# Score banks, maxima banks, and the begin and epilogue of the attention in a fused language-model layer

**Profile.** One profiled execution on the slowest core, in us unless ns is written; L12 is line 12 of the kernel. 1 busy time (PEld: TensorE's weight loads), 2 busy tenths in 40 slices (PEclk: granted clock), 3 DMA queues, 4 the chain that ended last, 5 costly groups with the idle time before them and its releaser, 6 DMA issues. The chain is left out here.

```text
span 780.8 us, 16072 instructions
## 1 busy us (share of the span) xinstructions
PE 637.9 (82%) x5679; PEld 430.2 (55%) x5680; DVE 453.8 (58%) x855; ACT 348.7 (45%) x650; POOL 377.7 (48%) x420
## 2 busy tenths in 40 slices
PE   0869899987677878788788774079999999999995
PEld 0436465655444444455454343067777777777774
DVE  2387789777754875857556126954444444444442
ACT  1443755672265465564755435623333333333331
POOL 2461521332827566493666003654555555555552
PEclk9989999998889999999989787589999999999999
DMA  4570000002010100040020033721222222222232
GB/s 125 179 268 1 1 2 2 1 2 74 22 55 2 53 24 3 7 131 1 2 83 4 26 95 95 148 74 28 42 45 42 41 40 40 41 40 40 40 43 25
DMA packets 32611, 38.83 MB, mean 50 GB/s; under 512 B 8256, under 2 KB 26448, under 8 KB 32560
## 3 DMA queue, kind: packets, MB, share of 16 engines
q1 hardware_dynamic: 23056, 25.78, 10.9%
q0 software_dynamic: 9504, 12.35, 9.3%
HBM read 28.59 MB, written 9.45 MB: 49 GB/s over the span
## 5 line engine op out<-in xcount | busy, mean ns | idle before, releaser
L1928 PE MATMUL psum<-w_gate_up,scratch 128*128 x936 | 146.2, 313 | 1.1 <-DVE scratch L1978 1.0
L1928 PEld LDWEIGHTS psum<-w_gate_up,scratch 128*128 128x128 f16 x936 | 90.3, 98 | 47.8 <-issue 2.1
L1512 DVE TENSOR_REDUCE scratch<-psum 128x2 f16<-128x768 f32 (+3 forms) x88 | 93.8, 1126 | 34.1 <-PE psum L1233 33.9
L1086 ACT ACTIVATE scratch<-psum 128x1024 f32<-128x1024 f32 (+1 forms) x96 | 85.2, 887 | 44.7 <-PE psum L1260 44.3
L1905 PE MATMUL psum<-scratch 128*128 x663 | 78.8, 273 | 2.2 <-DVE scratch L2006 2.2
L1858 POOL DMA_INDIRECT scratch<-weights,pick x39 | 37.0, 949 | 86.9 <-DVE scratch L1988 86.3
L1997 DVE SCALAR_TENSOR_TENSOR scratch<-psum,scratch 128x352 f32<-128x352 f32 x78 | 40.9, 525 | 62.6 <-ACT scratch L1961 62.6
L1961 ACT ACTIVATE scratch<-psum 128x352 f32<-128x352 f32 x78 | 36.1, 463 | 89.4 <-PE psum L1928 89.4
L1882 POOL DMA_INDIRECT out_y<-scratch,target x39 | 63.2, 1621 | 17.7 <-issue 11.3
L1905 PEld LDWEIGHTS psum<-scratch 128*128 128x128 f16 x663 | 64.7, 98 | 9.8 <-issue 2.5
L967 POOL TENSOR_TENSOR scratch<-scratch 128x256 f32<-128x256 f32 x32 | 23.2, 726 | 88.4 <-DVE scratch L1502 88.4
(11 more groups left out here) (234 smaller groups left out, 1268.2 us busy)
## 6 DMA issues: line engine op xcount, KB each, us to landing
w_gate_up<-in_wg SPq DMA_DIRECT2D x16, 352.0 KB, 8.2
w_gate_up<-in_wu SPq DMA_DIRECT2D x16, 352.0 KB, 4.4
n<-in_wd SPq DMA_DIRECT2D x40, 128.0 KB, 2.3
tokens<-n SPq DMA_DIRECT2D x4, 512.0 KB, 3.3
out_y<-h SPq DMA_DIRECT2D x4, 512.0 KB, 4.3
n<-in_wd SPq DMA_DIRECT2D x16, 64.0 KB, 2.4
scratch<-tokens,source POOLq DMA_INDIRECT x39, 2.8
scratch<-weights,pick POOLq DMA_INDIRECT x39, 2.3
```

Source lines behind the costliest of these rows:

```text
L1086: eng.activation(pT[:, g // 2 % 2, 2 * i:2 * i + 2, 0:w], ps[:, slot:slot + 2, 0:w], ACT.Exp)\
L1512: eng.tensor_reduce(mxn[:, :, a0:a0 + n, t], of_heads, AX.X, ALU.max, negate=True).then_inc(sem["mx"], 1)
L1928: m = eng.matmul(ps[:, 2 * u + which, 0:HH], xT[:, r, a, k, :], w[:, bass.ds(e * KC + k, 1), b, u * HH:(u + 1) * HH] .rearrange("p a n -> ...
```

**Old kernel.**

| | before |
|---|---|
| median of the runs, us | 777.66 |
| profiled execution, us | 782.55 |
| its span, us | 780.8 |
| PE busy | 637.9 us, 82% |
| DVE busy | 453.8 us, 58% |
| ACT busy | 348.7 us, 45% |
| POOL busy | 377.7 us, 48% |

**Reference program.**

```python
h = table[tokens] + bias
h = h + gated_linear_attention(layernorm(h))
x = layernorm(h)
n1 = rmsnorm(x, g1)
q, k, v = n1 @ wq, n1 @ wk, n1 @ wv          # 16 heads of 16
q, k = rope(q), rope(k)
att = softmax(where(causal, -inf, q @ k.T / 4)) @ v
g = x + att @ wo
n2 = rmsnorm(g, g2)
logits = n2 @ w_router                        # 8 experts, the 2 best are used
y = g + moe(n2, logits, wg, wu, wd)
out = h + y
```

**Patch.** The fp16 halves of the attention's weights and the first sequence's transposed, split activations are computed at the end of the linear attention. In the turns, score pieces alternate between banks 0, 1 and 5, 6, and a score piece waits for the exponentials of the piece two before it. The fills of maxima, and the projections, have banks 3 and 4 alone; a fill waits for the maxima of the fill before. The router of the sequence before the last, and the copy of the last turn's last outputs, change their places.

```diff
+def attention_inputs(s):
+    ar = Arena(s.scratch, s.scratch_words)
+    return ar, ar.take(KC, 2, T, dtype=F16), ar.take(KC, 2, 3 * D, dtype=F16)
...
                 o.after(eng.tensor_scalar(s.wqkv[:, k, 0:D], s.wqkv[:, k, 0:D], g1, QKV_SCALE * HD ** -0.5,
                                           ALU.mult, ALU.mult))
-                o.after(eng.tensor_scalar(s.wqkv[:, k, D:3 * D], s.wqkv[:, k, D:3 * D], g1, QKV_SCALE,
-                                          ALU.mult, ALU.mult))
+                eng.tensor_scalar(s.wqkv[:, k, D:3 * D], s.wqkv[:, k, D:3 * D], g1, QKV_SCALE,
+                                  ALU.mult, ALU.mult).then_inc(sem["fold"], 1)
+        def weight_low(k):
+            eng.wait_ge(sem["w16h"], k + 1)
+            eng.tensor_tensor(w16[:, k, 1, :], s.wqkv[:, k, :], w16[:, k, 0, :], ALU.subtract).then_inc(sem["w16"], 1)
...
                 fold_g1()
             if p + 2 == B:
                 low_half(4 * p + 4)
+                weight_low(0)
+                weight_low(1)
         first_factors(1)
...
             eng.activation(halves[:, 0, :], raw, ACT.Copy).then_inc(sem["whi"], 1)
+        def weight_high(k):
+            eng.wait_ge(sem["fold"], KC)
+            eng.wait_ge(sem["gp"], B * KC)
+            eng.activation(w16[:, k, 0, :], s.wqkv[:, k, :], ACT.Copy).then_inc(sem["w16h"], 1)
+        def n1_out(k):
+            eng.wait_ge(sem["n1Tp"], k + 1)
+            eng.activation(n1T[:, k, 0, :], ps[:, N1 + k, :], ACT.Copy).then_inc(sem["n1T"], 1)
         def results_out(b):
...
                 high_half(4 * p + 3)
             if p + 2 == B:
                 high_half(4 * p + 4)
+                for k in range(KC):
+                    weight_high(k)
         log_squares(B - 1)
         one_over_rms(B - 1)
+        for k in range(KC):
+            n1_out(k)
     @block.tensor
...
             elif b + 2 == B:
                 eng.wait_ge(sem["sg"], B * KC)
             eng.matmul(ps[:, msq_bank(b, k), :], c("headmean"), ogT_of(b)[:, k, :], start=True, stop=True).then_inc(sem["msp"], 1)
+        def n1_up(k):
+            for t in range(TT):
+                if k == 0:
+                    eng.wait_ge(sem["n1"], t + 1)
+                m = eng.transpose(ps[:, N1 + k, t * P:(t + 1) * P], s.n2[:, t, k * P:(k + 1) * P], c("ident"))
+            m.then_inc(sem["n1Tp"], 1)
...
             if pre:
                 scores(p + 1, 0)
                 keys_up(p + 1)
-        keep_busy(eng, s, 2, 6)
+        n1_up(0)
+        n1_up(1)
         last_outputs(0)
...
             eng.wait_ge(sem["dve"], o.n)
             eng.wait_ge(sem["rn1"], 1)
             for t in range(TT):
-                o.after(eng.tensor_scalar(s.n2[:, t, :], s.h[:, t, :], s.mv[:, 0, t, 0:1], s.rn[:, 0, 1, t:t + 1],
-                                          ALU.subtract, ALU.mult))
+                eng.tensor_scalar(s.n2[:, t, :], s.h[:, t, :], s.mv[:, 0, t, 0:1], s.rn[:, 0, 1, t:t + 1],
+                                  ALU.subtract, ALU.mult).then_inc(sem["n1"], 1)
+        def n1_low(k):
+            eng.wait_ge(sem["n1T"], k + 1)
+            eng.tensor_tensor(n1T[:, k, 1, :], ps[:, N1 + k, :], n1T[:, k, 0, :], ALU.subtract).then_inc(sem["n1L"], 1)
         moments(0)
...
             if pre:
                 gate(p + 1, 0)
                 gate(p + 1, 1)
+        n1_low(0)
+        n1_low(1)
         add_outputs(B - 1, 0)
         add_outputs(B - 1, 1)
...
-    ar = Arena(s.scratch, s.scratch_words)
+    ar, n1T, w16 = attention_inputs(s)
     raw = Arena(s.wqkv[:, :, :].rearrange("p k n -> p (k n)"), KC * 3 * D)
     heads = raw.take(TT, D)
-    n1T = ar.take(KC, 2, T, dtype=F16)
-    w16 = ar.take(KC, 2, 3 * D, dtype=F16)
...
     ps, c = s.psum, s.const
-    S_SLOTS, S_BANK, OUT, M_SLOTS, M_BANK, TAIL = 1, 0, 2, 2, 3, 7
+    S_BANK, OUT, M_BANK, TAIL = 0, 2, 3, 7
...
-    project_bank = lambda w, t: (S_BANK, S_BANK + 1, OUT, S_BANK if w else M_BANK + 3)[t] if w < 2 else M_BANK + t
+    project_bank = lambda w, t: (S_BANK, S_BANK + 1, OUT, S_BANK if w else M_BANK + 3)[t] if w < 2 else M_BANK + t % 2
+    score_bank = lambda u, p: S_BANK if p % 2 == 0 else M_BANK + 2
+    maxima_bank = lambda v, i: M_BANK + (2 * (i % 2) if v == 0 else 0)
...
                     tail_out("nT", (u - 3) // 2, 0)
             if has_after(u):
                 values_out(u + 2, TT - 1)
+            if u == U - 1:
+                quad_out(2 * U - 1)
             if routing_turn(u):
                 tail_out("nT", (u - 3) // 2, 1)
-        for k in range(KC):
-            eng.activation(w16[:, k, 0, :], s.wqkv[:, k, :], ACT.Copy).then_inc(sem["w16h"], 1)
-        for k in range(KC):
-            n1_out(0, k)
         values_out(0, 0)
         values_out(0, 1)
...
                 if b == 1:
                     eng.wait_ge(sem["mx"], NF)
                 else:
-                    eng.wait_ge(sem["va"], (2 * b - 1) * TT + KC)
+                    eng.wait_ge(sem["va"], 2 * b * TT)
...
         def project(v, t):
-            if t == 0:
-                eng.wait_ge(sem["n1L"], (v // 2 + 1) * KC)
-                if v == 0:
-                    eng.wait_ge(sem["w16"], KC)
-                if v >= 2:
-                    eng.wait_ge(sem["mx"], v * NF)
+            if t == 0 and v >= 2:
+                eng.wait_ge(sem["n1L"], v // 2 * KC)
+                eng.wait_ge(sem["mx"], v * NF)
+            if v >= 2 and t >= 2:
+                eng.wait_ge(sem["va"], v * TT + t - 1)
             if v == 1:
                 eng.wait_ge(sem["va"], (1, 2, 3, TT + 1)[t])
...
             f, (t, a0, n) = v * NF + i, FILLS[i]
             width = (t + 1) * P
-            bank = M_BANK + 2 * (f % M_SLOTS)
+            bank = maxima_bank(v, i)
             eng.wait_ge(sem["stT"], 2 * (v * TT + t + 1))
-            if i == 0:
-                eng.wait_ge(sem["n1L"], min(B, (v + 1) // 2 + 1) * KC)
+            if i == 0 and v:
+                eng.wait_ge(sem["n1L"], min(B - 1, (v + 1) // 2) * KC)
             if i == (0 if v else 1):
                 eng.wait_ge(sem["va"], (v + 1) * TT)
-            if i >= M_SLOTS:
-                eng.wait_ge(sem["mx"], f + 1 - M_SLOTS)
+            if v:
+                eng.wait_ge(sem["mx"], f)
+            elif i >= 2:
+                eng.wait_ge(sem["mx"], f - 1)
...
         def scores(u, p):
             g = u * NP + p
             qd, lev, i = PIECES[p]
-            a, bank = 2 * qd + i, S_BANK + 2 * (g % S_SLOTS)
-            if g >= S_SLOTS:
-                eng.wait_ge(sem["exp"], g + 1 - S_SLOTS)
+            a, bank = 2 * qd + i, score_bank(u, p)
+            if g >= 2:
+                eng.wait_ge(sem["exp"], g - 1)
+            elif g == 0:
+                eng.wait_ge(sem["va"], 2 * TT)
             else:
-                eng.wait_ge(sem["va"], 2 * TT)
+                eng.wait_ge(sem["mx"], NF)
...
                     n1_up((u + 3) // 2, k)
             if u == U - 1:
                 weighted_values(u, 5)
-            if routing_turn(u):
-                eng.wait_ge(sem["nT"], (last + 1) * KC)
+            elif routing_turn(u):
                 router(last)
...
-        for k in range(KC):
-            n1_up(0, k)
         fill()
...
         queries_back(2 * U - 1, LAST_OUT)
         heads_up(B - 1, 1, LAST_OT)
         last_output_projection(1)
-        keep_busy(eng, s, S_BANK, 14)
+        router(B - 2)
+        keep_busy(eng, s, S_BANK, 8)
...
                 add_attention(u // 2 - 1, 1)
             if u == U - 1:
                 layernormed(B - 1)
-            if routing_turn(u):
+            if routing_turn(u) and u < U - 1:
                 logits((u - 3) // 2)
             if new_sequence(u):
...
-        for k in range(KC):
-            eng.wait_ge(sem["w16h"], k + 1)
-            eng.tensor_tensor(w16[:, k, 1, :], s.wqkv[:, k, :], w16[:, k, 0, :], ALU.subtract).then_inc(sem["w16"], 1)
-        for k in range(KC):
-            n1_low(0, k)
         o.after(eng.memset(sq[:, :, :, 3 * HD:ST], 0.0))
         o.after(eng.memset(sk[:, :, :, 3 * HD:ST], 0.0))
         o.after(eng.memset(sk[:, :, :, 3 * HD:3 * HD + 1], 1.0))
+        rotate(0, 0)
+        rotate(0, 1)
         for u in range(3):
             o.after(eng.memset(va[:, u, :, UH * (HD + 1):VW], 0.0))
             o.after(eng.memset(vh[:, u, :, :, HD:HD + 1], 1.0))
-        rotate(0, 0)
-        rotate(0, 1)
         rmsnormed(1)
...
         divided(2 * U - 1, LAST_OUT)
         for i in range(2):
             add_attention(B - 1, i, LAST_Y + i)
+        logits(B - 2)
         n2_and_h(B - 1)
         logits(B - 1)
```

More of the change, by code:

```diff
@@ L198, in linear_attention @@
     last_oS = more.take(KC, T)
+    n1T, w16 = attention_inputs(s)[1:]
     oS_of = lambda b: last_oS if b + 1 == B else oS
@@ L210, in linear_attention @@
     BANKS_0 = dict(T0=6, T1=7, gk=7, q=2, k=3, v01=0, v23=1, g0=4, g1=5, ksT=6)
-    SP, Y, Y_LAST = 6, (7, 6), (4, 5)
+    SP, Y, Y_LAST, N1 = 6, (7, 6), (4, 5), 2
     msq_bank = lambda b, k: k if b + 1 == B else 7 - k
```

(12 more changed lines are left out.)

**Forecast.** The prediction took TensorE's program order, with its waits for ScalarE and VectorE, to bound each attention turn. Its terms, -20 + 26 - 3.3 - 2.3 = 0.4 us, gave 778 us, with a range of 770 to 787.

**Outcome.** The edit cost 7.0% of the run time.

The kernel became slower: 835.36 us (832.19 to 836.82) against 779.69 us (777.64 to 784.71), a ratio of 1.0698 with a 95% interval from 1.0632 to 1.0765. The forecast of 778 us, 770 to 787, missed it. The four executions after the change had a granted clock of 0.87 to 0.88 over their span; the profiled one before had 0.935.

A forecast was written before the change was run, and what follows sets the result against it.

The forecast's parts named there:

- That the clock would stay: Whole kernel: the sum of -20 + 26 - 3.3 - 2.3 us holds no term for a change of clock.
- a way to a gain: Last turn: fewer stalls keep the clock up, gain 8 us; faster by over 1% had chance 0.13.
- The fills' waits: Seven turns: a fill right after a fill holds TensorE about 1.1 us, five pairs a turn, 26 us more in all.
- The exponentials' waits: Attention turns: score pieces' waits for ScalarE mostly go with a second bank pair, about 20 us saved, 6 in the last turn.
- The wait of 2.60 us: Turn 3: this wait for exponentials stands behind a late VectorE, so its 2.60 us was not expected to turn into time.
- The begin and the epilogue: Begin: copies, transposes and low parts move ahead, 3.3 us saved; epilogue: router leaves the path, with half a microsecond's copy, 2.3 us.
- The way to slower that was named: Odd turns: late maxima delay VectorE 3 us, projections hold TensorE, 790 us; slower by over 1% had chance 0.18.

**Why the prediction was wrong.**

The prediction took the waits for exponentials to fall by 20 us, the fills' waits to grow by 26 us, 3.3 us to be won at the begin and 2.3 us in the epilogue, and forecast 778 us, no change. The kernel took 835.36 us against 779.69 us.

**The main cause: with one pair of banks for the maxima, filling and reducing alternate, and the waits both cost their length and bring TensorE's clock down.** With the banks put back as before and the new begin and epilogue kept, the kernel took 778.95 us. With the single pair for the maxima and also a single pair for the scores it took 843.35 us, so the second score pair is not what makes it slow; and the projections, whose four banks became two in both kernels, were idle for 0.1 us in the turns, so it is the maxima's pair. In the seven turns with fills, 62.7 us longer than before, TensorE waited 43.0 us more for VectorE's reduces, and was busy 37.9 us longer with the same work at a granted clock of 0.75 instead of 0.93.

**That the clock would stay: the step that failed.** The sum had durations at the full clock only, and no term for its fall; the prediction named the clock only as a way to a gain. Ten of the eleven fills of a turn stand in five pairs, one fill right behind the other. Waits of 1.15 to 1.42 us before the second fills, five in each turn, came in the place of waits of 0.73 us at most, and the clock went from 0.93 to 0.75. The number of TensorE's waits in the seven turns hardly changed (60 before, 63 after); their sum did, from 44 to 69 us, and the longest single one was 2.6 us before and 2.5 us after. With five dummy matmuls (1.38 us) in each of these waits, and the fills as serial as ever, the clock was 0.95, the seven turns took 250.2 us instead of 278.8, and the kernel 804.97 us. TensorE's busy time without the dummies was 169.1 us, no more than before. That is 28.6 us through the clock, nearly half of the turns' growth. The Trainium skill, in "TensorE: Matmul & The Clock Gate", section "A second HAM failure mode: psum-queue depth-cycling", tells of a kernel that cycles through PSUM banks and idles briefly between groups of matmuls so often that the clock swings between its two levels. By that rule the clock would swing in the turns with fills; the trace agrees: within one turn two matmuls of 512 columns take 0.39 us in some places and 0.61 us in others, and the granted clock of the seven stretches lies between 0.65 and 0.86, where it was 0.79 to 1.00 before.

**The fills' waits: right in kind, mis-sized.** The prediction divided a merged row of four reduces, 4.09 us, by four, took the 1.02 us for the price of one and 1.1 us for a wait, and came to 26 us more over the seven turns. It measured 43.0 us. The row holds two reduces of 1,024 elements a partition and two of 768, and its reduces overlap at their ends. Two of them taken singly, from the kernel before:

```profile
318.60 0.95 DVE L1512 TENSOR_REDUCE scratch<-psum 128x2 f16<-128x768 f32 x1
324.74 1.22 DVE L1512 TENSOR_REDUCE scratch<-psum 128x2 f16<-128x1024 f32 x1
```

A fill that shares its banks waits for the whole of one: 1.23 us and the hand-overs (0.03 us to VectorE, 0.15 us back) make 1.42 us, and 0.96 us make 1.15. The 35 second fills of a pair waited 46.4 us, 1.33 us each, where 35 times 1.1 us, 38.5 us, were counted. And the first fill of a pair can wait too, for the second fill of the pair before: 13 such waits took 6.7 us, where none were counted. The last 2.4 us are what the prediction took off its own count, from 28.4 us to 26. With the second fill of each pair moved to the end of its piece the waits were still 45.3 us: where five pieces in a row have fills, fill and reduce follow each other as one chain, every 2.1 us.

**The exponentials' waits: right, and more than forecast.** The forecast was 20 us, 14 of them in the seven turns and 6 in the last. In the seven turns they fell from 21.1 us to 1.2 us, and in the last from 6.3 us to 2.1 us, 24.1 us in all. The wait of 2.60 us that the prediction left standing, as VectorE was late there, is not among those of the kernel after. But they are not a gain of that size: with one score pair beside the maxima's single pair only 10.7 us of them were left in the seven turns, presumably because ScalarE catches up while TensorE waits for VectorE. The second score pair is worth little once the fills wait.

**The begin and the epilogue: not contradicted, and too small to tell.** With these two parts of the change alone the trace is 2.5 us shorter at the begin (3.3 forecast) and 1.2 us behind the last fills (2.3 forecast), and the ratio of 0.9978 (0.9949 to 1.0007) can't be told from 1. Traces with the same begin have it at 205.4 to 208.2 us, against 210.2 us in the one trace before. In the change itself the part behind the eighth transpose of the maxima is 6.6 us shorter: the last turn, which has no fills, and the epilogue take 48.8 us instead of 58.2, and routing and experts, which the change leaves as they were, 2.9 us more. The 9.4 us stand beside 8.3 us forecast (6 and 2.3), but in part by luck: TensorE waited 4.2 us less for exponentials there, and was busy 5.7 us less at a granted clock of 0.88 instead of 0.80. With a single score pair and the maxima's single pair this part was 52.3 us, with 6.1 us of waits for exponentials and a clock of 0.92, so the clock rises there without the second score pair. Why it rises stays open.

**The way to slower that was named** (VectorE's normalising and rotating pushed back in odd turns, 790 us) was not the one that came: the projections did not wait for VectorE (0.1 us idle in the seven turns). The turns with an even number, counted from 0, grew by 5.3 to 10.3 us and the odd ones by 9.7 to 11.0: the seven stretches went from 27.6, 29.3, 30.6, 30.5, 34.8, 30.5 and 32.5 us to 36.9, 40.3, 38.2, 40.2, 45.1, 40.2 and 37.8 us.

**What to carry to other kernels.**

Taking the second buffer from a pair that two engines hand back and forth puts the whole of the consumer's time and both hand-overs on the producer; before moving a buffer from one such pair to another, count how often each would wait, not which of the waits is longer today. When a change makes TensorE wait for more time in all, even in pieces of about a microsecond, give its clock a term of its own in the sum: read the granted clock of the stretch, and work out what the same matmuls would take at the lower level. Dummy matmuls sized to the wait tell the clock's share from the wait's own, and too many of them (2.05 us for a wait of 1.42 us) hide the answer. Before dividing a merged row of the profile by its count, see whether its instructions are of one size, and whether they overlap.

**What the runs showed of the hardware.**

- The granted clock of seven turns fell from 0.93 to 0.75 though no wait of a fill was longer than 1.42 us and no wait of TensorE there longer than 2.5 us; with the waits before second fills taken up by dummy matmuls it was 0.95.
- A VectorE reduce from PSUM to fp16 takes 1.22 to 1.23 us for 1,024 fp32 elements a partition and 0.95 to 0.97 us for 768. In a row they start 1.13 to 1.15 us and 0.86 us after one another, as their ends overlap; a producer that waits for one pays the whole of it.
- The hand-over from TensorE's last matmul to VectorE's reduce took 0.03 us, and the one from the reduce back to TensorE's next matmul 0.15 us.
- Eight dummy matmuls of 128 columns in fp32 took 2.05 us and five took 1.38 us, both at a granted clock of 0.95 or more in the turns.
